# Perceiver attention block: projections in three rounded passes, joint norm chains, and query squares on ScalarE

## The edit

- The weights `wq` and `wkv` and the turned, scaled and biased rows are split into a rounded high part and the rest (`fp32r`), and each float32 matmul of the projections becomes three rounded passes: high x high, low weights x high rows, high weights x low rows.
- The eviction of a turned block is now: ScalarE writes `xhi` from PSUM for both halves, ScalarE writes `xhi` less the bias into a spare buffer (`unbiased`), and VectorE makes `xlo` from the PSUM bank and that buffer and frees the bank. The weights' high parts are ScalarE's, their rests GpSimd's.
- The projection of the next batch's queries moves ahead of the output projection.
- The norms of the expert input of batch b-1 and of the next batch's two context blocks get their statistics at the first three steps of a batch's attention, with one joint inverse root for all of them. The second context block's norm leaves the projection stage.
- The squares of the queries are made by ScalarE from PSUM; the inverse norms of queries and of the first key block share one chain.
- The first two probability tiles of a head pair are added in one operation; before, the first was copied.

```diff
             def project_keys(g):
-                for k in range(KC):
-                    ring.wait_evacuated(pe, ("xT", g, k))
+                pe.wait_ge(x_high, KC * (g + 1))
                 for p in range(NPAIR):
                     bank = ring.take(pe, ("kT", g, p))
+                    cols_of = slice(p * P, (p + 1) * P)
                     for k in range(KC):
-                        last = pe.matmul(bank, wkv[:, k, p * P:(p + 1) * P], xnT[:, g % 2, k, :],
-                                         start=(k == 0), stop=(k == KC - 1))
+                        for part in range(2):
+                            pe.matmul(bank, wkv_parts[:, part, k, cols_of], xhi[:, g % 2, k, :], start=(k == 0 and part == 0), stop=False)
+                    if p == 0:
+                        wait_low(pe, g)
+                    for k in range(KC):
+                        last = pe.matmul(bank, wkv_parts[:, 0, k, cols_of], xlo[:, g % 2, k, :], start=False, stop=(k == KC - 1))
                     last.then_inc(unit_done, 1)
...
             def token_major(key, g, i, w):
                 bank = ring.take(pe, key)
                 for t in range(2):
...
                     for k in range(KC):
-                        last = pe.matmul(bank[:, t * D:(t + 1) * D],
-                                         xnT[:, g % 2, k, (2 * i + t) * P:(2 * i + t + 1) * P], w[:, k, :],
-                                         start=(k == 0), stop=(k == KC - 1))
+                        for part in range(2):
+                            pe.matmul(dst, xhi[:, g % 2, k, rows_of], w[:, part, k, :], start=(k == 0 and part == 0), stop=False)
+                        last = pe.matmul(dst, xlo[:, g % 2, k, rows_of], w[:, 0, k, :], start=False, stop=(k == KC - 1))
...
-                project_rows(g)
+                    pe.wait_ge(w_high, 3)
+                    pe.wait_ge(w_low, 3)
+                    pe.wait_ge(wout_loaded, 16)
+                if b == 0:
+                    project_queries(g)
+                project_values(g)
                 transposes(g + 2)
...
                     transposes(g + 4)
                     project_keys(g + 3)
+                    project_queries(g + 3)
...
                 out_projection(b)
...
@@ ScalarE
             def evac_turned(g):
-                ring.wait_done(act, ("xT", g, 1))
...
-                act.activation(xnT[:, g % 2, 1, :], ring.bank(("xT", g, 1)), ACT.Identity, bias=col(n + "_b1"),
-                               scale=col(n + "_g1")).then_inc(ring.evacuated(("xT", g, 1)), 1)
+                for k in range(KC):
+                    ring.wait_done(act, ("xT", g, k))
+                    act.activation(xhi[:, g % 2, k, :], ring.bank(("xT", g, k)), ACT.Identity, bias=col(f"{n}_b{k}"),
+                                   scale=col(f"{n}_g{k}")).then_inc(x_high, 1)
...
+                for k in range(KC):
+                    act.wait_ge(x_high, KC * g + k + 1)
+                    act.activation(unbiased(g, k), xhi[:, g % 2, k, :].bitcast(F32), ACT.Identity,
+                                   bias=negated[:, COLS.index(f"{n}_b{k}"):COLS.index(f"{n}_b{k}") + 1]).then_inc(x_unbiased, 1)
...
             def queries(b):
...
+                    act.activation(qsq[:, 2 * i:2 * i + 2, :].rearrange("p t d -> p (t d)"), ring.bank(key), ACT.Square)
                     copies(("q", 3 * b, i), qn[:, 2 * i:2 * i + 2, :].rearrange("p t d -> p (t d)"))
@@ VectorE
             def evac_turned(g):
...
-                dve.tensor_scalar(xnT[:, g % 2, 0, :], ring.bank(key), col(n + "_g0"), col(n + "_b0"),
-                                  ALU.mult, ALU.add).then_inc(ring.evacuated(key), 1)
+                for k in range(KC):
+                    key = ("xT", g, k)
+                    dve.wait_ge(x_unbiased, KC * g + k + 1)
+                    dve.scalar_tensor_tensor(xlo[:, g % 2, k, :], ring.bank(key), col(f"{n}_g{k}"), unbiased(g, k),
+                                             ALU.mult, ALU.subtract).then_inc(ring.evacuated(key), 1)
...
             normalize(0)
...
+            norm_stats(1, 0)
+            norm_stats(2, 1)
             evac_turned(0)
-            normalize(1)
+            norm_inverses(0, 2, False)
+            norm_apply(1, 0)
             key_low(0)
             evac_turned(1)
+            norm_apply(2, 1)
...
             for b in range(B):
                 g = 3 * b
-                normalize(g + 2)
-                query_norms(b)
+                query_sums(b)
                 evac_turned(g + 2)
                 key_sums(g)
+                query_norms(b)
                 key_low(g + 1)
-                key_norms(g, 1)
                 query_low(b)
...
-                key_norms(g + 1, 2)
+                key_norms(g + 1)
+                batched = ([("h", b - 1)] if b else []) + ([g + 4, g + 5] if b + 1 < B else [])
+                first = 0 if b else 1
                 for p in range(NPAIR):
                     for j in range(KT0):
-                        if j < SUMMED_DVE[p]:
+                        if 1 <= j < SUMMED_DVE[p]:
                             add_probs(b, p, j)
-                        if j == 1 and p == 0 and b:
-                            normalize(("h", b - 1))
-                        if j == 10 and p == 0 and b + 1 < B:
-                            normalize(g + 4)
+                        if p == 0 and j < len(batched):
+                            norm_stats(batched[j], first + j)
+                        if p == 0 and j == 2:
+                            norm_inverses(first, len(batched), False)
+                            norm_apply(batched[0], first)
+                        if p == 0 and j in (5, 7) and (j - 3) // 2 < len(batched):
+                            norm_apply(batched[(j - 3) // 2], first + (j - 3) // 2)
```

More of the change, by code:

```diff
@@ L139, in build @@
         rows = sb("rows", [P, NROW])
-        mv = sb("mv", [P, 4, TB, 2])
+        mv = sb("mv", [P, 5, TB, 2])
         st = sb("st", [P, TB, 6])
-        rstd = sb("rstd", [P, 4, TB])
+        rstd = sb("rstd", [P, 5, TB])
         nwt = sb("nwt", [P, 2, 3, 48])
@@ L206, in build @@
         phase_at = at[0]
-        wq = place(at, "wq", [P, KC, D])
-        wkv = place(at, "wkv", [P, KC, 2 * D])
+        wq_parts = place(at, "wq_parts", [P, 2, KC, D], F32R)
+        wkv_parts = place(at, "wkv_parts", [P, 2, KC, 2 * D], F32R)
         wout = place(at, "wout", [P, KC, D])
         xn = place(at, "xn", [P, 2, TB, D])
-        xnT = place(at, "xnT", [P, 2, KC, S])
+        xhi = place(at, "xhi", [P, 2, KC, S], F32R)
+        xlo = place(at, "xlo", [P, 2, KC, S], F32R)
         khi = place(at, "khi", [P, NPAIR, KT0 * P], F32R)
@@ L229, in build @@
         probs = place(at, "probs", [P, NPROB, 2, S])
+        wkv = nc.alloc_sbuf_tensor_at("wkv", [P, KC, 2 * D], F32, offset=probs_at)
+        wq = nc.alloc_sbuf_tensor_at("wq", [P, KC, D], F32, offset=probs_at + KC * 2 * D * 4)
         qsq = nc.alloc_sbuf_tensor_at("qsq", [P, TB, D], F32, offset=probs_at + (NPROB - 1) * 2 * S * 4)
@@ L233, in build @@
         den = place(at, "den", [P, S])
+        qs = nc.alloc_sbuf_tensor_at("qs", [P, TB, D], F32, offset=at[0])
         attnT = place(at, "attnT", [P, NPAIR, S])
+        negated = place(at, "negated", [P, len(COLS)])
         ctx_in = place(at, "ctx_in", [P, 2, TB, D])
@@ L320, in build @@
         small_loaded = sem("small_loaded")
-        wa_loaded = sem("wa_loaded")
+        wkv_loaded = sem("wkv_loaded")
+        wq_loaded = sem("wq_loaded")
+        wout_loaded = sem("wout_loaded")
+        w_high = sem("w_high")
+        w_low = sem("w_low")
+        x_high = sem("x_high")
+        x_unbiased = sem("x_unbiased")
+        negated_made = sem("negated_made")
         wb_loaded = sem("wb_loaded")
@@ L444, in sums_added, with wait_low, unbiased @@
             return b * sum(SUMMED_DVE) + sum(SUMMED_DVE[:p]) + j + 1
+        def wait_low(eng, g):
+            for k in range(KC):
+                ring.wait_evacuated(eng, ("xT", g, k))
+        def unbiased(g, k):
+            if g % 3 == 2:
+                return (den, rden)[k][:, :]
+            return qn[:, 2 * k:2 * k + 2, :].rearrange("p t d -> p (t d)")
         def tile_of(n):
@@ L701, in _ @@
             transposes(0)
-            pe.wait_ge(wa_loaded, 48)
+            pe.wait_ge(w_high, 1)
+            pe.wait_ge(w_low, 1)
             for b in range(B):
@@ L1172, in row_onehots @@
                 last.then_inc(rowhot_ready, 1)
+            weight_parts = [(wkv_parts[:, :, :, 0:D], wkv[:, :, 0:D]), (wkv_parts[:, :, :, D:2 * D], wkv[:, :, D:2 * D]), (wq_parts, wq)]
+            for i, (parts, full) in enumerate(weight_parts):
+                pool.wait_ge(w_high, i + 1)
+                pool.tensor_tensor(parts[:, 1, :, :], full[:, :, :], parts[:, 0, :, :].bitcast(F32), ALU.subtract).then_inc(w_low, 1)
             add_bias(0)
@@ L1260, in _ @@
         def _(act):
-            act.dma_start(wkv[:, :, :], a["wkv"]).then_inc(wa_loaded, 16)
```

(104 more changed lines are left out.)

31 lines of the change are left out of this document (17 added, 14 removed).

## What the kernel has to compute

```python
def _L0_xattn_ref(x, latents, mask, ...):       # x: the context, latents: layernorm of the residual
    xn = layernorm(x, ln_x_g, ln_x_b)
    ln = layernorm(latents, ln_l_g, ln_l_b)
    q = ln @ W_q
    kv = jnp.concatenate([xn @ W_kv, ln @ W_kv], axis=1)
    k, v = (kv[..., :INNER], kv[..., INNER:])
    q, k, v = (to_heads(q), to_heads(k), to_heads(v))
    qn = rmsnorm(q, q_gamma) * SCALE
    kn = rmsnorm(k, k_gamma)
    sim = jnp.einsum('bhid,bhjd->bhij', qn, kn)
    sim = jnp.where(full_mask[:, None, None, :], sim, neg)
    attn = jax.nn.softmax(sim.astype(jnp.float32), axis=-1).astype(sim.dtype)
    out = jnp.einsum('bhij,bhjd->bhid', attn, v)
    return out.transpose(0, 2, 1, 3).reshape(b, nl, INNER) @ W_out + b_out
```

## Baseline

| | before |
|---|---|
| time, median of 3 | 938.82 us (938.41 to 940.71) |
| profiled execution, its time | 937.02 us |
| its span | 935.3 us |
| mean granted TensorE clock | 0.94 |
| PE busy | 792.3 us (85%) |
| DVE busy | 681.9 us (73%) |
| ACT busy | 441.4 us (47%) |
| POOL busy | 287.0 us (31%) |

### Profiler output for the unedited kernel

One profiled execution on the slowest core, in us unless ns is written; L12 is line 12 of the kernel. 1 busy time (PEld: TensorE's weight loads), 2 busy tenths in 40 slices (PEclk: granted clock), 3 DMA queues, 4 the chain that ended last, 5 costly groups with the idle time before them and its releaser, 6 DMA issues.

```text
span 935.3 us, 12985 instructions
## 1 busy us (share of the span) xinstructions
PE 792.3 (85%) x4114; PEld 545.3 (58%) x4114; DVE 681.9 (73%) x1882; ACT 441.4 (47%) x847; POOL 287.0 (31%) x305
## 2 busy tenths in 40 slices
PE   4999999899989999879994798899974519999990
PEld 2654674367437644567871466576753408888870
DVE  5879778987888578865555745659689686777866
ACT  2378357536753574213331326362622407777750
POOL 2010010021011001165535680434323063766730
PEclk9999999999999999979997999999988758999995
DMA  8000000000000000649976410000000421755618
GB/s 262 30 1 23 23 1 23 23 23 1 23 1 1 1 24 1 267 127 305 293 176 196 133 46 1 1 23 0 23 1 0 161 87 51 255 179 192 231 51 281
DMA packets 47795, 82.88 MB, mean 89 GB/s; under 512 B 5649, under 2 KB 36369, under 8 KB 47473
## 3 DMA queue, kind: packets, MB, share of 16 engines
q1 hardware_dynamic: 39664, 60.15, 18.9%
q0 software_dynamic: 7632, 20.85, 7.6%
q10 hardware_dynamic: 432, 1.05, 0.4%
HBM read 60.14 MB, written 21.89 MB: 88 GB/s over the span
## 4 chain that ended last, share of the span: by engine, by line
PE 59%; DVE 18%; ACT 9%; issue 6%; POOL 4%; DMA 3%; SPq 0%; DVEq 0%; ACTq 0%; POOLq 0%
PE acc_psum L615 9%; PE ring_psum L603 7%; PE ring_psum L571 5%; PE ring_psum L556 4%; PE ring_psum L843 3%; PE ring_psum L991 3%; PE ring_psum L781 2%; PE ring_psum L583 2%; PE ring_psum L862 2%; PE ring_psum L793 2%; PE acc_psum L781 2%; PE ring_psum L1013 2%; ACT h_parts L1635 2%; DVE prod L2151 2%; ACT h L1633 1%
## 5 line engine op out<-in xcount | busy, mean ns | idle before, releaser
L1767 DVE TENSOR_TENSOR psums<-psums,probs 128x1024 f32<-128x1024 f32 x80 | 97.9, 1224 | 17.8 <-ACT probs L1344 10.7
L1344 ACT ACTIVATE probs<-ring_psum,mbias,rkey 128x512 f32<-128x512 f32 x128 | 89.6, 778 | 31.8 <-issue 11.3
L615 PE MATMUL acc_psum<-probs,vals 128*64 128x512 f32 x384 | 96.3, 610 | 2.4 <-ACT probs L1344 2.4
L1171 POOL TENSOR_SCALAR rowhot<-iota,rrow 128x128 f16<-128x128 f32 x32 | 22.6, 723 | 194.8 <-DVE rtile L1858 194.8
L1256 POOL DMA_INDIRECT y_choices<-y,y_to x40 | 42.3, 1057 | 47.1 <-DVE y L2347 38.0
L1187 POOL DMA_INDIRECT xg<-h_rows,source x47 | 44.6, 950 | 34.8 <-PE ring_psum L773 30.7
L615 PEld LDWEIGHTS acc_psum<-probs,vals 128*64 128x64 f32 x384 | 24.0, 136 | 48.5 <-issue 42.0
L1344 ACT ACTIVATE probs<-ring_psum,lbias,rkey 128x512 f32<-128x512 f32 x64 | 44.4, 782 | 15.9 <-PE ring_psum L603 13.0
L1243 POOL DMA_INDIRECT xg<-l_rows,source x40 | 46.7, 1166 | 16.6 <-issue 9.4
L843 PE MATMUL ring_psum<-ctx_t,uT 128*128 128x512 f32 x100 | 48.3, 622 | 2.8 <-ACT uT L1422 1.6
L991 PE MATMUL ring_psum<-eT_parts,w_parts 128*128 128x320 f32 x288 | 47.0, 316 | 3.6 <-issue 2.3
(11 more groups left out here) (407 smaller groups left out, 1972.0 us busy)
## 6 DMA issues: line engine op xcount, KB each, us to landing
w<-in_w SPq DMA_DIRECT2D x32, 512.0 KB, 6.6
y_rows<-ysb SPq DMA_DIRECT2D x47, 128.0 KB, 4.2
ctx_in<-in_ctx SPq DMA_DIRECT2D x8, 512.0 KB, 3.9
e_gu<-in_e_gu SPq DMA_DIRECT2D x1, 4096.0 KB, 14.3
ctx_t<-in_ctxT SPq DMA_DIRECT2D x8, 512.0 KB, 5.5
ctx_n<-in_ctx SPq DMA_DIRECT2D x8, 512.0 KB, 5.8
y_choices<-zeros SPq DMA_DIRECT2D x1, 4096.0 KB, 16.7
y_both<-y_choices SPq DMA_DIRECT2D x16, 256.0 KB, 5.6
```

Source lines behind the costliest of these rows:

```text
L615: last = pe.matmul(acc_psum[h * DH0:(h + 1) * DH0, m % 2, :], vals[:, j, (2 * p + h) * DH0:(2 * p + h + 1) * DH0], probs[:, n % NPROB, h, ...
L1344: act.activation(probs[:, n % NPROB, h, :], ring.bank(key), ACT.Exp, bias=lbias[:, :] if j < TB else mbias[:, b, j - TB:j - TB + 1], scale ...
L1767: dve.tensor_tensor(dst, dst, src, ALU.add).then_inc(psums_added, 1)
```

## Measured

Run time went down by 0.65%.

| | before | after |
|---|---|---|
| time, median | 941.05 us (938.41 to 945.10, 6 runs) | 934.03 us (931.84 to 936.80, 6 runs) |
| ratio to before | | 0.9935, 95% interval 0.9915 to 0.9956 |
| profiled execution, its time | 937.02 us | 936.08 us |
| its span | 935.3 us | 934.3 us |
| mean granted TensorE clock | 0.94 | 0.93 |

The kernel became faster by 0.65%, some 6 us. (The kernel before was run three times more, which moved its median from 938.82 to 941.05 us.) The two profiled executions differ by only 1 us, because 5 us more passed behind the cross-attention in that execution of the changed kernel, in stages that the change does not touch, at a mean clock of 0.89 there for 0.90.

The account below looks back on a forecast made before the run. TensorE was taken to bound the projections in the first 390 us, VectorE attention of batches 1 and 2. Passes -17, new projection waits +6, start +2, attention -1 gave about -10 us: 929 us, range 915 to 941.

Parts of the forecast that it names:

- Direction: Whole kernel: faster by over 0.3% at 0.74, within 0.3% at 0.11, slower at 0.15.
- main mechanism: First 390 us, projections: TensorE ends most waits there, so shorter rounded passes act directly on the time, 17 us for four batches.
- The term for attention: Attention of batches 1 and 2, VectorE the limit: lost operations against bunched statistics, 1 us gained in each; -1 in the sum.
- the forecast's sum: Whole kernel: -17 passes, +6 new projection waits, +2 start, -1 attention: about -10 us, 929 us.
- The passes' size: Projections: key block 2.8 us for 3.54, row block 2.9 for 3.45; 4.4 us a batch, 17 us for four.
- the 7 in the sum: The sum's terms other than the passes: +6 projection waits, +2 start, -1 attention.
- What comes back in the projections: Projections: longer evictions, query chain and next norm add 1 to 3 us of TensorE waits a batch; +6 in the sum.
- The start: Before the first block: two norm statistics stand ahead of it, about 2 us more.
- I count that as 1 us gained in each: Attention of batches 1 and 2: VectorE loses query squares, first copies and one Newton chain, but three statistics bunch.
- a bunch: Start of attention, batches 1 and 2: three norm statistics now stand together on VectorE, set against its lost operations.
- The strongest way to the other side: Bunched norms stall exponentials some 5 us in each of two batches, longer query chain eats the rest: about 944 us; slower 0.15.
- The query squares: Counted among the operations VectorE loses in attention of batches 1 and 2, 1.22 us.

## Looking back

### Why the prediction was right, and where terms were wrong

The forecast was 929 us in 915 to 941, faster by 10 us; measured were 934.03 us, 0.65% or about 6 us less. Direction and main mechanism were right. The term for attention had the wrong sign, and misses of opposite sign partly cancel, so part of the closeness is luck: up to the one-hots behind the last batch's attention the profiles give +1.5 us at the start, -11.9 in the three later projection stages, +5.4 in the three attentions and -0.9 in the last batch, where the forecast's sum has about -1, -8, -1 and nothing.

**The main cause.** The three rounded passes shorten TensorE's work where TensorE sets the time. With float32 matmuls put back alone the kernel took 946.57 us, 1.1% (some 10.5 us) more than with the passes, and its attention stages did not move. Against the kernel before this is 0.47% *more*, so all the rest of the change costs about 4.4 us. But the passes keep their gain only together with the other two parts. With the norms put back to their old places the kernel took 952.63 us, 1.16% *above* before: with the queries moved ahead and shorter passes, TensorE has only 2.9 us of values between the output projection and the next block's transposes, and the block's norm, 5.4 us on VectorE, is bare there: TensorE waited 3.4 us a batch for it, and worked at half clock after it. With the queries put back as well it took 939.36 us, 0.21% below before, with an interval that reaches up to no difference. So moving and joining the norms is worth 1.8% to this kernel: it takes a norm off a path that the rest of the change had uncovered. Moving it into attention does that, but does not suffice: with three separate chains, all inside attention, the kernel took 945.87 us, 0.55% above before, and TensorE waited 12.1 us for VectorE's sums. The new evictions, the joint chain of queries and keys and the merged first addition were not tried alone.

**The passes' size: right a block, too large in all.** Forecast 2.8 us a block of keys and 2.9 us a block of rows from the starts of passes in another stage; measured 2.75 and 2.87 us. Four batches of this were to give 17 us. With the float32 matmuls put back, the three later projection stages grew by 3.6, 2.1 and 3.7 us, not by 4.4 each, and the time by some 10.5 us. So the passes gave 10.5 us for 17, and all the rest cost 4.4 us for the 7 in the sum.

**What comes back in the projections: less than forecast.** 1 to 3 us of waits a batch were expected from the longer evictions and the query chain, 1.5 in the sum, which leaves a gain of 2.8 us a batch. The stretches from a batch's last denominators to the next first exponential shrank by 4.5, 3.0 and 4.5 us. The query transposes wait 0.4 us a batch, and the 0.6 us a batch that TensorE had waited before the output projection are gone. The middle stretch holds a part at a lower clock (0.59 from 214 to 218 us).

**The start: not shown.** The first exponential came 1.5 us later, which looks like the 2 us that the forecast gives for two more norm statistics. But a batch's projections lie there too, so that by its own sum the forecast was about 1 us *earlier* (-4.4 for passes, +1.5 for waits, +2). Part of the difference can be the clock: 0.83 from 30 to 40 us in the changed kernel's profile, 1.00 before. Two other executions with the same first batch reached the exponentials at 56.0 and 60.3 us, the later one at a clock of 0.67 from 40 to 50 us, so this term is loose.

**Attention: wrong.** This is the step that failed, on the attention of batches 1 and 2: "I count that as 1 us gained in each" (the sum took 1 us for both). Attention of batches 0 to 2 grew by 1.3, 2.6 and 1.6 us, 5.4 us together. I counted the operations that VectorE loses and set against them no more than a bunch. One of those operations was never there: the squares of the queries stood in the projection stage, which ran from 98.54 to 136.72 us before the change.

```profile
113.31 1.21 DVE L1742 TENSOR_TENSOR qsq<-qn 128x1024 f32<-128x1024 f32 x1
```

And the second context block's norm, which the projection stage had carried, is now VectorE's work inside attention. The busy times of the three attentions say so. Before (DVE's is the third number behind the length):

```profile
54.05:98.54 44.49, 44.19 (x252) 19.10 (x249) 35.81 (x55) 33.93 (x49) 0.00 (x0) 1.00 0.05 13
136.72:188.59 51.87, 48.56 (x277) 22.37 (x274) 46.04 (x113) 35.11 (x52) 0.59 (x1) 1.00 0.07 21
226.79:279.69 52.90, 49.61 (x278) 22.87 (x275) 46.03 (x113) 35.12 (x53) 1.61 (x3) 0.97 0.03 11
```

and after:

```profile
55.57:101.32 45.75, 45.05 (x252) 19.28 (x251) 38.34 (x70) 33.83 (x49) 0.00 (x0) 1.00 0.08 24
135.05:189.50 54.45, 50.10 (x278) 24.25 (x279) 47.17 (x117) 35.30 (x53) 0.61 (x2) 0.97 0.09 30
224.73:279.19 54.46, 48.73 (x278) 22.83 (x279) 47.20 (x117) 35.22 (x53) 0.62 (x2) 1.00 0.03 10
```

VectorE's busy time in attention rose by 2.5, 1.1 and 1.2 us, it did not fall. That the norms are the reason is shown by putting them back: the three attentions then took 44.51, 51.35 and 51.38 us, and 44.52, 51.86 and 52.93 us with the queries put back as well, no longer than before the change but for 0.03 us. The lower clock in batch 1 (0.97) is not the reason: the second of these kernels had 0.55 in the first 3.8 us of that attention.

The new order adds waits in batches 1 and 2: the expert norm waits for two other blocks' statistics before its inverse root, so TensorE stood 2.0 and 3.3 us before that norm's transposes, where it did not wait before the change. When the norms were spread over later steps, with one chain of 2.2 us more, these waits went, the wait for the routing rose by 3 us, and the time stayed (934.88 us). So removing the bunch alone gains nothing that can be measured. In batch 0, where the spreading adds no chain, attention took 45.79 us for 45.75: there it is the load and not the order. In batches 1 and 2 load, order and that further chain were not separated.

**The strongest way to the other side** was that the bunched norms stall the exponentials some 5 us in each of two batches while a longer query chain eats the rest, 944 us. The first half came: the exponentials paused 4.1 and 5.1 us while TensorE waited for the expert norm; the longest pause around that norm was 2.4 us before the change. But attention grew by 2.6 and 1.6 us only, and the query chain cost TensorE 1.3 us in three batches.

**The query squares** were listed as relief. They give none that can be measured: with them back on VectorE the kernel took 935.51 us, since VectorE waits there for the low part of the next block anyway (3.55 us with the squares on ScalarE, 2.29 us with them on VectorE).

### What to carry to other kernels

When one engine's work gets shorter, look at what its old length was hiding: here a norm that 6.9 us of matmuls had covered was bare behind 2.9 us of them, and shorter passes with the queries moved ahead lost 1.2% until the norm moved too. Work moved out of one stage has to be counted as load in the stage that takes it, not only as relief in the one it leaves. A short wait of TensorE costs more than its length if the clock falls after it: here waits of 3.4 us were followed by up to 10 us at half clock.

### What the runs showed of the hardware

A float32 matmul of 256 columns took 0.43 us of TensorE (6.91 us for 16 of them), three rounded passes of the same size 0.36 us, all with their weight loads hidden.

After waits of 3.4 us before the transposes, in the kernel with the old norms, the granted clock was 0.50 (1.2 GHz for 2.4) for some 10 us between batches 1 and 2, and the 16 small matmuls of the key squares took 3.21 us there for 1.68 at full clock. A wait of 3.3 us in attention of the changed kernel, at 236 us, was followed by no fall: the clock was 1.00 from 236 to 248 us. With the query squares back on VectorE, a wait as long (3.35 us, ended at 150 us) before the same transposes one batch earlier was followed by a mean of 0.53 from 151 to 158 us. The Trainium skill, "TensorE: Matmul & The Clock Gate", section "HAM oscillation — how this bites in real kernels", describes waits that throttle the array again so that each next burst starts cold; the first and the last of these traces agree, the one between shows that not every wait of about this length does it.

A joint chain is nearly free in width. From VectorE's timeline of the changed kernel (start us, us, line, operation), a step for one norm and one for three:

```profile
128.04 0.16 DVE L1729 TENSOR_TENSOR nwt<-nwt 128x4 f32<-128x4 f32 x1
...
146.41 0.17 DVE L1729 TENSOR_TENSOR nwt<-nwt 128x12 f32<-128x12 f32 x1
```

The Trainium skill, "VectorE: DVE Perf Modes", section "The TRN2 errata — SBUF-src ops pay a fixed extra latency per instruction", says that such operations pay a fixed cost each; these rows agree.
